# Low part of the first weight and row statistics later in VectorE's order, two index conversions on ScalarE

**Profile.** One profiled execution on the slowest core, in us unless ns is written; L12 is line 12 of the kernel. 1 busy time (PEld: TensorE's weight loads), 2 busy tenths in 40 slices (PEclk: granted clock), 3 DMA queues, 4 the chain that ended last, 5 costly groups with the idle time before them and its releaser, 6 DMA issues.

```text
span 676.2 us, 9025 instructions
## 1 busy us (share of the span) xinstructions
PE 630.8 (93%) x3368; PEld 522.0 (77%) x3368; DVE 370.3 (55%) x596; ACT 207.4 (31%) x330; POOL 183.5 (27%) x224
## 2 busy tenths in 40 slices
PE   3799899999999997999999999999999999996965
PEld 2688778878999866888888888888888888885851
DVE  7999477779754468823323323323323323365957
ACT  2476545526433414810120120120120120102245
POOL 5634574235554235120020020020020020024321
PEclk9799999889999998999999999999999999997988
DMA  6032242637474748101001001001002001040004
GB/s 218 33 106 83 96 156 98 209 104 252 153 251 139 265 148 305 65 29 63 0 1 62 1 0 62 0 0 62 0 0 62 0 0 62 3 152 16 1 2 124
DMA packets 28414, 57.23 MB, mean 85 GB/s; under 512 B 3188, under 2 KB 8070, under 8 KB 28248
## 3 DMA queue, kind: packets, MB, share of 16 engines
q1 hardware_dynamic: 24328, 43.86, 18.5%
q0 software_dynamic: 4048, 12.85, 6.0%
HBM read 39.66 MB, written 17.04 MB: 84 GB/s over the span
## 4 chain that ended last, share of the span: by engine, by line
PE 82%; DVE 7%; DMA 3%; issue 3%; ACT 2%; POOL 2%; DVEq 0%; SPq 0%; POOLq 0%; ACTq 0%
PE bank L1452 76%; PE bank L1467 2%; PE bank L1706 1%; DMA wc_raw<-wc_in 1%; DMA bias<-bias_in 1%; PE bank L1505 1%; DVE oh_rows L987 1%; DVE oh_cols L987 1%; PE bank L1735 1%; DVE stats L943 1%; ACT xhT L709 1%; DVE b L1437 1%; PE bank L1516 1%; DMA mixed<-y_dram 0%; DVE x L1280 0%
## 5 line engine op out<-in xcount | busy, mean ns | idle before, releaser
L1452 PE MATMUL bank<-c_hi,AT 128*128 128x512 f32 x448 | 175.6, 392 | 0.0
L1452 PE MATMUL bank<-c_lo,AT 128*128 128x512 f32 x448 | 175.0, 391 | 0.0
L709 ACT ACTIVATE c_hi<-b,degs 128x512 fp32r<-128x512 f32 x56 | 40.5, 724 | 259.5 <-DVE b L1308 259.2
L1308 DVE SCALAR_TENSOR_TENSOR b<-bank,degs,b 128x512 f32<-128x512 f32 x56 | 42.0, 750 | 120.8 <-PE bank L1452 116.8
L1452 PE MATMUL bank<-wc_hi,xT_hi 128*128 128x512 f32 x256 | 100.8, 394 | 0.0
L1452 PE MATMUL bank<-wc_lo,xT_hi 128*128 128x512 f32 x256 | 100.1, 391 | 0.0
L1452 PE MATMUL bank<-wc_hi,xT_lo 128*128 128x512 f32 x256 | 100.0, 390 | 0.0
L1452 PEld LDWEIGHTS bank<-c_hi,AT 128*128 128x128 f32 x448 | 84.7, 189 | 17.5
L1452 PEld LDWEIGHTS bank<-c_lo,AT 128*128 128x128 f32 x448 | 84.6, 189 | 17.5
L613 POOL TENSOR_TENSOR wc_lo<-wc_raw,wc_hi 128x2048 fp32r<-128x2048 f32 x6 | 27.6, 4606 | 252.2 <-ACT wc_hi L709 252.2
L1303 DVE TENSOR_TENSOR b<-bank,b 128x512 f32<-128x512 f32 x56 | 38.6, 689 | 88.5 <-PE bank L1452 88.5
(11 more groups left out here) (252 smaller groups left out, 1034.6 us busy)
## 6 DMA issues: line engine op xcount, KB each, us to landing
exp_raw<-w_in SPq DMA_DIRECT2D x16, 512.0 KB, 5.9
wc_raw<-wc_in SPq DMA_DIRECT2D x8, 1024.0 KB, 5.2
at_dram<-at_stage SPq DMA_DIRECT2D x16, 256.0 KB, 2.2
AT<-at_dram SPq DMA_DIRECT2D x8, 512.0 KB, 6.4
mixed<-y_dram SPq DMA_DIRECT2D x8, 512.0 KB, 7.3
x<-x_in SPq DMA_DIRECT2D x8, 256.0 KB, 7.5
x_dram<-xrows SPq DMA_DIRECT2D x8, 256.0 KB, 2.0
x_spill<-x SPq DMA_DIRECT2D x8, 256.0 KB, 4.5
```

Of the source, the lines that this page charges most:

```text
L709: nc.scalar.activation(out_ap, in_ap, ACT.Copy, scale=scale).then_inc(done, 1)
L1308: return nc.vector.scalar_tensor_tensor(bs[i][:, m, :], bank[4 + m % banks][:, :], degs[:, factor, m:m + 1], bs[i][:, m, :], ALU.mult, ALU ...
L1452: return nc.tensor.matmul(out_ap, lhsT, rhs, start=start, stop=stop)
```

**Timings so far.**

| what | value |
|---|---|
| median of 3 runs | 679.24 us |
| profiled execution: its time, its span | 677.94 us, 676.2 us |
| PE (TensorE matmul) busy | 630.8 us, 93% |
| DVE (VectorE) busy | 370.3 us, 55% |
| ACT (ScalarE) busy | 207.4 us, 31% |
| POOL (GpSimd) busy | 183.5 us, 27% |
| chain that ended last | PE 82%, DVE 7%, DMA 3%, issue 3%, ACT 2%, POOL 2% |
| 12.8 to 25.1 us | PE busy 7.17, DVE busy 12.22, granted clock 0.92 |
| 25.1 to 33.1 us | PE busy 7.94, DVE busy 7.57, granted clock 0.69 |
| 33.1 to 70.2 us | PE busy 37.10, DVE busy 34.54, granted clock 1.00 |

**Reference program.**

```python
edge_index = jnp.stack([src, dst])             # 32768 edges, sorted by dst
x = x + gcn(layernorm(x), edge_index, W0, b0)  # this stage
x = x + moe_ffn(layernorm(x))                  # 8 experts, top 2, and a shared one
x = x + cheb(layernorm(x), edge_index, Wc, b1) # 8 Chebyshev terms
x = x + fp8_linear(layernorm(x), Wf)

def gcn(x, edge_index, weight, bias):
    adj = jnp.zeros((n, n))
    adj = adj.at[edge_index[0], edge_index[1]].set(1.0)
    adj = adj.at[edge_index[1], edge_index[0]].set(1.0)
    adj = adj + jnp.eye(n)
    dinv = 1.0 / jnp.sqrt(jnp.sum(adj, axis=1))
    return (adj * dinv[:, None] * dinv[None, :]) @ (x @ weight) + bias
```

**Patch.** The conversion of `slo` and the copy of the turned source indices to `sT` are done by ScalarE, ahead of its work on the first weight, and the source indices are turned in bank 4 instead of bank 2. On VectorE, the statistics of block 2 and later come one group later (after groups 3, 5, ... 13 instead of 2, 4, ... 12), and the low part of the first weight is made after group 3, block 2's statistics and block 0's low part, instead of after group 2 and those statistics.

```diff
 (ScalarE)
+            act.wait_ge(idx_rows, 1)
+            copy(slo[:, :], slo_i[:, :], idx_rows)
+            act.wait_ge(idx_turned, 1)
+            copy(sT[:, :].rearrange("p (t h) -> p t h", h=2),
+                 bank[4][:, 0:2 * P].rearrange("p (h t) -> p t h", h=2), idx_kept)
             act.wait_ge(w0_ld, 16)
             copy(w0_hi[:, :, :], w0_raw[:, :, :], w0_split)
...
 (VectorE)
-            nc.vector.tensor_scalar(slo_i[:, :], src_i[:, :], SL - 1, None, ALU.bitwise_and)
+            nc.vector.tensor_scalar(slo_i[:, :], src_i[:, :], SL - 1, None, ALU.bitwise_and).then_inc(idx_rows, 1)
...
-            nc.vector.tensor_copy(slo[:, :], slo_i[:, :]).then_inc(idx_rows, 1)
...
-            turned = bank[2][:, :].rearrange("p (c h t) -> p c t h", c=2, h=2)
+            turned = bank[2][:, 0:2 * P].rearrange("p (h t) -> p t h", h=2)
...
-            nc.vector.tensor_copy(sT[:, :].rearrange("p (t h) -> p t h", h=2), turned[:, 1, :, :]).then_inc(idx_kept, 1)
...
                         if g:
                             group(g).then_inc(oh_ready, 1)
-                        if g == 2 * kt and kt + 1 < NB:
-                            first_stats(kt + 1)
-                        if g == 2:
-                            w0_low()
+                        if g in (0, 3, 5, 7, 9, 11, 13):
+                            first_stats((g + 1) // 2 if g else 1)
                     if kt:
                         turn_lo(0, kt - 1)
+                    if kt == 1:
+                        w0_low()
...
 (TensorE)
-            pe.wait_ge(idx_rows, 2)
+            pe.wait_ge(idx_rows, 3)
             for c, rows in enumerate((joint, slo)):
                 for h in range(2):
-                    last = nc.tensor.transpose(bank[2][:, (2 * c + h) * P:(2 * c + h + 1) * P], rows[:, h * P:(h + 1) * P], ident[:, :])
+                    last = nc.tensor.transpose(bank[2 + 2 * c][:, h * P:(h + 1) * P], rows[:, h * P:(h + 1) * P], ident[:, :])
             last.then_inc(idx_turned, 1)
```

More of the change, by code:

```diff
@@ L970, in _ @@
             dve.wait_ge(idx_turned, 1)
-            turned = bank[2][:, :].rearrange("p (c h t) -> p c t h", c=2, h=2)
+            turned = bank[2][:, 0:2 * P].rearrange("p (h t) -> p t h", h=2)
             dve.wait_ge(consts, 3)
-            nc.vector.tensor_tensor(rel[:, :].rearrange("p (t h) -> p t h", h=2), turned[:, 0, :, :],
+            nc.vector.tensor_tensor(rel[:, :].rearrange("p (t h) -> p t h", h=2), turned,
                                     tbase[:, :].rearrange("p (t h) -> p t h", h=2), ALU.subtract).then_inc(idx_kept, 1)
-            nc.vector.tensor_copy(sT[:, :].rearrange("p (t h) -> p t h", h=2), turned[:, 1, :, :]).then_inc(idx_kept, 1)
             dve.wait_ge(off_row, 1)
@@ L1023, in general_path @@
                 dve.wait_ge(slow_consts, 7)
-                nc.vector.tensor_copy(jT[:, :].rearrange("p (t h) -> p t h", h=2), turned[:, 0, :, :])
+                nc.vector.tensor_copy(jT[:, :].rearrange("p (t h) -> p t h", h=2), turned)
                 nc.vector.tensor_copy(sF[:, :], sT[:, :])
```

**Effect.** The kernel now needs 0.53% less time.

The kernel after took 675.24 us, the median of 6 runs (673.81 to 676.29), beside 679.37 us for the kernel before on the same chip: 4.1 us less, a ratio of 0.9947 (95% interval 0.9933 to 0.9962). In the second session it took 675.4 us beside 678.59 us, a ratio of 0.9945 (0.9924 to 0.9967).

What follows compares the result with a forecast made beforehand. VectorE was taken to bound the first stage before 25 us, TensorE from about 33 us; the pair of groups 6 and 7 at 36.7 instead of 40.58 us gave 679.24 - 3.9 = 675.3 us, range 672.9 to 678.2.

Steps and rivals of the forecast that it cites:

- Where the new limit lies: First stage: VectorE late through group 5, which ends near 30.9 us; pair of groups 6 and 7 starts at 36.7.
- The old end of group 5: VectorE, first stage: group 5 ended near 32.05 us before, where the next subtraction starts.
- The later groups: First stage: group 7 ready about 38.1 us, TensorE wants it at 38.4; VectorE's lead then grows 0.3 us a turn.
- The term that was mis-sized: Start of VectorE's path: taking two conversions off it saves about 0.35 us, from the 0.42 us row.
- What the sum held without naming it: First stage: pair of groups 6 and 7 starts at 36.7 us instead of 40.58, 3.9 us gained.
- The danger that did not come: Waits of about 1 us before groups 3 and 5 keep TensorE's clock low; kernel takes 680 us; slower: chance 0.05.
- That the gain lasts: After the first stage's early delay: waits are mostly TensorE's, so the time gained, 3.9 us, should last.

**Why the prediction was right, and where a step missed.**

The prediction said 3.9 us less, 675.3 us, and 675.24 us was measured, 4.1 us less. That they agree to 0.1 us is partly chance: in a second session the same two kernels lay 3.2 us apart. The main cause of the outcome: the low part of the first weight (2.3 us on VectorE) and a block's row statistics (0.8 us) no longer run ahead of the one-hot rows of group 3, for which TensorE stood idle 3.98 us and after which its clock was at the low level. TensorE now starts that group at 21.63 us instead of 25.16, its first product at 25.31 instead of 30.34, and the pair of groups 6 and 7 at 36.56 instead of 40.58. Of these 4.02 us, 2.24 are the clock, which no longer falls there (that much the old order gained when added matmuls kept TensorE busy ahead of group 3), and the other 1.78 are that VectorE is ready earlier. They are carried to the end of the stage, where TensorE sets the pace.

- **Where the new limit lies.** The forecast held that VectorE would become the limit through group 5, since all its items but the fourth statistics still come ahead of it, and that the gain is therefore less than the 5 us by which the first product moves. TensorE starts group 5 at 30.83 us after waiting 0.87 us for it (30.9 was reckoned), and the pair at 36.56 (36.7 reckoned). The old end of group 5 was put at 32.05 us where the profile has 32.02, which changes nothing.
- **The later groups.** VectorE was reckoned to be just in time for group 7 and then to pull ahead. Its rows for group 7 end at 37.8 us, before TensorE wants them, and no further wait appears; its lead grows by 0.4 us a pair (7.00 us beside TensorE's 7.41), not 0.3; from 33.1 to 70.2 us TensorE is busy for all 37.10 us.
- **The term that was mis-sized.** The two conversions were put at 0.35 us, the time of one of them on VectorE. The first group now starts 8.21 - 7.68 = 0.53 us earlier, and with the conversions put back on VectorE the pair came 0.56 and 0.54 us later. The missing 0.2 us is the other conversion, of `slo`. TensorE waits for it and for `joint` before it turns the indices. In the kernel before the conversion ended last, at 5.61 + 0.28 = 5.89 us, and the transposes started at 6.04. In the kernel after ScalarE has done it by 5.31 us, `joint` ends last, at 5.21 + 0.48 = 5.69, and the transposes start at 5.83. In the run with added matmuls on TensorE, where VectorE's conversion ended at 6.14 us, they started at 6.29. Each time that is 0.14 to 0.15 us after VectorE's last result.
- **What the sum held without naming it.** The prediction told the gain as lateness removed, and mentioned the clock only as a danger to the new order. It subtracted from the pair's start in the old trace (40.58 us), and more than half of the 4.02 us lay in that number as low clock: with the order of before and 14 idle-time matmuls added on TensorE ahead of group 3, the pair followed group 3 after 13.18 us instead of 15.42, 2.24 us less, and the kernel took 676.22 us beside 678.74. The sum came out since the new stretch was reckoned from durations at full clock, and the danger that it would not be did not come.
- **The danger that did not come.** The prediction feared that short waits would hold the clock low. TensorE's granted clock was 1.00 from 12.8 to 33.1 us with waits of 0.98 and 0.87 us, and it held over one of 1.77 us; after 3.20 and 3.98 us of idle time it was 0.50, and group 3's 16 matmuls took 2.28 and 2.27 us instead of 1.31. The granted clock is to be read beside durations: group 0's matmuls, up to 15.4 us, are slow in both kernels (0.63 us for 128x512 instead of 0.38) although the profile gives 1.00 there too. The Trainium skill, "TensorE: Matmul & The Clock Gate", section "What's actually happening", says that the throttled state is the default and activity releases it, with 1.2 GHz and 2.4 GHz as the two levels seen; the traces agree, with matmuls that take 1.7 times as long after the idle time.
- **The shares of the parts.** Put back alone into the kernel after, and measured beside 678.74 us for the kernel before, the low weight's place costs 1.72 us at the pair (38.28 us, 677.01 us in all), the statistics' place 0.79 us (37.35 us, 675.52 us in all), the conversions 0.56 us (37.12 us; 673.99 and, in a second session beside 678.59, 675.13 us in all). They sum to 3.07 us and not 4.02, because the low clock is no fixed price. From group 3 to the pair TensorE took 13.18 us at full clock, 14.45 (1.27 more) with only the low weight put back, where it had been idle 3.20 us, and 15.42 (2.24 more) in the kernel before, where it had been idle 3.98 us. The difference of 0.97 us shows only with all three put back. The statistics and the conversions alone cost no clock (granted 1.00 from 12.8 to 33.1 us with either).
- **That the gain lasts.** It does in the medians (4.1 us, then 3.2 us), but the profiled execution after is only 1.7 us under that of before. The 4.01 us are still there at 116.71 us. Then the lead changes where TensorE's clock is low for another length of time: a stretch near 117 us took 7.49 us (before: 6.14), yet 3.54 us are left at 256 us. The first 12 products behind that point took 4.83 us at a granted clock of 0.55 (before: 3.69 at 0.75), and 28 matmuls from 619 us on 8.21 at 0.77 (before: 7.54 at 0.84), which leaves 1.8. None of these places is touched by the change, but the first 12 products behind 256 us took longer in both profiles of the kernel after (4.83 and 5.09 us) than in the one of the kernel before, and whether that is chance or comes with the earlier arrival stays open.

**What to carry to other kernels.**

When an engine sits idle for one late operand, look at what its producer runs ahead of that operand but what is needed only later: moving 3.1 us of such work behind it, with two conversions given to another engine, gained 4 us here in the first stage. Price an idle gap on TensorE by its length and by the durations of the matmuls behind it: the second part was more than half; where the order cannot be changed, a few matmuls nobody reads, placed in the gap, brought 2.2 us. Read parts smaller than the spread of whole runs from the start of one fixed later instruction, and profile the same kernel twice before explaining a difference further down, since a difference in the middle need not reach the end.

**What was not expected of the hardware.**

The two profiles of the same kernel differ in where TensorE's clock is low. Matmuls of 128x512 in the stretch after the narrow gate matmuls take 0.63 us at the low level and 0.39 at the full one. In the kernel after's first profile they are still slow at 123.58 us:

```profile
121.87 0.63 PE L1455 MATMUL bank<-xT_lo,ws_hi 128*128 128x512 f32 x1
122.30 0.63 PE L1455 MATMUL bank<-xT_hi,ws_lo 128*128 128x512 f32 x1
122.72 0.63 PE L1455 MATMUL bank<-xT_hi,ws_hi 128*128 128x512 f32 x1
```

In its second profile they are fast at that point:

```profile
122.00 0.39 PE L1455 MATMUL bank<-xT_hi,ws_hi 128*128 128x512 f32 x1
122.22 0.39 PE L1455 MATMUL bank<-xT_lo,ws_hi 128*128 128x512 f32 x1
122.45 0.39 PE L1455 MATMUL bank<-xT_hi,ws_lo 128*128 128x512 f32 x1
```

By the profile TensorE was busy for all of 112 to 126 us in both, so the clock also fell in a stretch without idle time, among matmuls 8 and 16 columns wide. They slow down at 117.70 us in the first profile and at 118.03 in the second, and full speed is back by 124.64 and by 121.53 us.

GpSimd was slower beside one of VectorE's conversions at the start. One of its constants, timeline of the kernel before and then of the kernel after:

```profile
5.64 0.40 POOL L575 TENSOR_SCALAR_AFFINE_SELECT earlier<-earlier 128x128 bf16<-128x128 bf16 x1
```

```profile
5.64 0.29 POOL L575 TENSOR_SCALAR_AFFINE_SELECT earlier<-earlier 128x128 bf16<-128x128 bf16 x1
```

It takes 0.40 us while VectorE converts 256 elements in a row (5.61 us) and 0.29 us without; with the conversions put back it is 0.40 us again. TensorE does not wait for this constant, so it has no part in the 0.5 us above. The Trainium skill, "SBUF — State Buffer", section "SBUF: two separate sides", says that a pair of ports which these two engines share is an exclusive lock, held for a whole instruction by whichever starts first while the other waits, and that VectorE needs it in a 2-port mode or, beside GpSimd work that reads SBUF, with two inputs in SBUF. Here the two instructions overlapped by 0.25 us and the constant took 0.11 us longer; no run shows in which mode the conversion ran or isolated the port.
